# Products that nobody reads, put by TensorE into the bank that its next transposes overwrite

## The chip, the cores and the metric

One Trainium2 chip, one of its cores. The metric is the device time of one execution of the program in microseconds (us); the figure for a kernel is the median of its runs, and lower is better.

## What is computed

The input is 32 sequences of 512 tokens with 256 features, all in f32. Two layers run one after the other, each as `x = x + s * silu(ffn(...))`:

```
xn = layernorm(x)
s  = L0_attn(xn)        # global latent attention, then local windowed attention, with rope and qk norm
g  = silu(L0_ffn(xn))   # xn @ Hadamard, rounded to 4 bits per token, times ternary weights
x  = x + s * g
xn = layernorm(x)
s  = L1_attn(xn)        # linear recurrence with complex decay, plus a skip
g  = silu(L1_ffn(xn))   # top-1 mixture of 8 experts with a capacity
x  = x + s * g
```

The change touches the 4-bit rounding alone, or rather TensorE's wait for it: `xh = xn @ H`, a scale per token from the largest absolute value, `round(xh / scale)` clipped to -8..7, and these whole numbers are then multiplied by ternary weights.

## The kernel before

The program has two parts. The first is a software pipeline over the 32 sequences: in every turn of it eight stages work, each on a sequence of its own (`front` on the newest, then `attend_global`, `gating`, `between`, `attend_local`, `ending`, `back`, `recur`). Each engine has its own stream of instructions with these stages woven together by tables of ticks (`PLAN` for TensorE, `WHEN` for the others); `weave` takes the pieces in the order of their ticks. Turns -2 to 1 and the last ones are written out; the 28 between run in a loop whose body is two turns, an even and an odd one. The second part runs the experts over gathered rows and is not touched.

TensorE, VectorE, ScalarE and GpSimd meet through semaphores. Five banks of PSUM, `work[0]` to `work[4]`, serve all products but the scores. Who uses which bank, and in what order, is fixed by `BANK_OF`; a user waits until the one before it in that bank has been read (`taken`), and says when it has written (`made`). `keep_busy`, `bank`, `taken`, `free_at` and `used` in the code below speak of that.

The place of the change on TensorE is the piece with tick `qT` of `front` (lines 1020 to 1028). `front` transposes the normalized input (`xT`), projects it (`p0_0` to `p0_3`, L895 with `wqkv`) and multiplies it with the Hadamard matrix (`had0`, `had1`, L895 with `had`). VectorE rounds that in `quantize`: for each half a maximum (L1568), scales (L1570, L1571) and two products into `rounded` (L1573), which frees the bank of `had1`; then two passes over all of it (L1580, L1581), of which the second writes `q_int` and raises `q_int_ready`. TensorE, at tick `qT`, waits for `q_int_ready`, transposes `q_int` with eight bf16 matmuls into bank 0 (L1027), and raises `made("qT")`; VectorE copies the result to `q_intT` (L1584). The bank's user before `qT` is `had1`, and the one after it is `o0_0`, the output projection of the global attention (L895 with `wo`).

Woven into the same stretch are the pieces of other stages: the recurrence's inputs (`u1_0`, `u1_1`, L1055), the last steps of the global attention (scores L943, products with the probabilities L970, transposes of their sums L978), the transposes of `attn` (`a0_0`, `a0_1`, L885, which VectorE copies to `attnT` at L1533), and `o0_0`, `o0_1`. At `o1_0`, the local attention's output projection, the change has a second place (in `finish`).

Of the kernel before, what the change touches and what calls it, by code (L numbers as in the profile page):

```python
# [33 lines left out]
KT = D // P  # L34
# [47 lines left out]
def came(s, lag=1):  # L82

    return not isinstance(s, int) or s >= lag
# [149 lines left out]
def build_program(nc, a, out):  # L234
    ctx = ExitStack()
    with ctx:
        def sb(name, shape, dt=F32):
            return ctx.enter_context(nc.sbuf_tensor(name, [P] + shape, dt))
# [33 lines left out]
        ident = sb("ident", [P])  # L272
# [14 lines left out]
        bT = [sb(f"bT{c}", [KT, D]) for c in range(2)]  # L287
# [23 lines left out]
        qT = [sb(f"qT{k}", [H // 2, S], F16) for k in range(2)]  # L311
# [150 lines left out]
        def uses_before(name, s, plain=False):  # L462
            t = s - OFFSET_OF[name]
            uses = [(n, off) for n, off in BANK_USES[place(name)] if not (plain and n[0] == "O")]
            k = uses.index((name, OFFSET_OF[name]))
            if isinstance(s, int):
                return sum(turns_done(t, off) + (i < k and runs(t, off)) for i, (_, off) in enumerate(uses))
            return s * len(uses) + (k + sum(off for _, off in uses) - OFFSET_OF[name] * len(uses))

        def place(name):  # L470
            return BANK_OF[name]
# [7 lines left out]
        def bank(name):  # L479
            return work[place(name)]  # L480

        def made(name):
            return work_made[place(name)]

        def taken(name):
            return work_taken[place(name)]
# [4 lines left out]
        def taken_at(name, s):  # L491
            return uses_before(name, s) + 1

        def free_at(name, s):

            return uses_before(name, s)

        def used(name, s):
            return not isinstance(s, int) or uses_before(name, s) > 0

        def wait_taken(eng, s, *names, then=None):

            for name in names:
                if then is not None and place(then) == place(name) and not later(name, then, s):
                    continue
                if not any(place(o) == place(name) and before(name, o, s) for o in names):
                    eng.wait_ge(taken(name), taken_at(name, s))

        def before(name, other, s):

            if isinstance(s, int):
                return taken_at(name, s) < taken_at(other, s)
            return taken_at(name, NSEQ // 2) < taken_at(other, NSEQ // 2)

        def later(name, then, s):

            if isinstance(s, int):
                return not used(then, s) or taken_at(name, s) > free_at(then, s)
            return taken_at(name, NSEQ // 2) > free_at(then, NSEQ // 2)
# [342 lines left out]
        def _(pe):  # L862
            mm = pe.matmul
# [3 lines left out]
            for k in range(KT):  # L867
                last = mm(work[0][:, k * P:(k + 1) * P], downT[0:LAT, k * P:(k + 1) * P], ups[0:LAT, :],
                          start=True, stop=True)
# [8 lines left out]
            def transposes(s, src_at, names):  # L878

                for k, name in enumerate(names):  # L880
                    if used(name, s):
                        pe.wait_ge(taken(name), free_at(name, s))
                    w = bank(name)
                    for t in range(T):
                        last = pe.transpose(w[:, t * P:(t + 1) * P], src_at(t, k), ident[:, :])  # L885
                    last.then_inc(made(name), 1)

            def token_major(s, name, lhs, rhs, tiles, n):

                if used(name, s):  # L890
                    pe.wait_ge(taken(name), free_at(name, s))
                w = bank(name)
                for j, t in enumerate(tiles):
                    for k in range(len(lhs)):
                        last = mm(w[:, j * n:(j + 1) * n], lhs[k](t), rhs[k], start=(k == 0), stop=(k == len(lhs) - 1))  # L895
                last.then_inc(made(name), 1)

            def tok(buf, t):
                return buf[:, t * P:(t + 1) * P]

            def tiles(buf):
                return [lambda t, k=k: tok(buf[:, k, :], t) for k in range(KT)]
# [25 lines left out]
            def attend(s, b, kind):  # L928
# [28 lines left out]
                if kind == 0:  # L957
                    yield from finish(s, b, kind, LOCAL_AT)

            def weighted(s, b, kind, g, kb):  # L960

                n = g * T + kb
                name = f"O{kind}_{g}"
                pe.wait_ge(probs_masked.sem, probs_masked.at(s, kind, n + 1))
                if kb == 0 and used(name, s):
                    pe.wait_ge(taken(name), free_at(name, s))
                w = width(kind, kb)
                pr = probs_view(kind, kb)
                for j in range(GH):
                    last = mm(bank(name)[32 * j:32 * j + 32, kb * P:kb * P + w], v_sb[2 if kind else b][:, kb, 2 * (g // 2) + j % 2, :],  # L970
                              pr[:, j, :], start=(kb == 0), stop=(kb == T - 1), skip_group_check=(kind == 1))
                last.then_inc(pv_done.sem, 1)

            def to_tokens(s, kind, g):
                name = f"r{kind}_{g}"
                pe.wait_ge(taken(name), free_at(name, s))
                for t in range(T):
                    last = pe.transpose(bank(name)[:, t * P:(t + 1) * P], oT[g % 2][:, t * P:(t + 1) * P], ident[:, :])  # L978
                last.then_inc(made(name), 1)

            def finish(s, b, kind, tick):

                for n in range(LAG):
                    yield tick + STEP * n
                    weighted(s, b, kind, *STEP_ORDER[STEPS_A - LAG + n])
                yield tick + WHEN["t3"]
                to_tokens(s, kind, KVH - 1)
                yield TICK[f"a{kind}_0"]
                for g in (2, 3):
                    name = f"r{kind}_{g}"  # L990
                    pe.wait_ge(taken(name), taken_at(name, s))
                transposes(s, lambda t, k: attn[:, t, k * P:(k + 1) * P], [f"a{kind}_0", f"a{kind}_1"])
                for n in range(2):
                    yield TICK[f"o{kind}_{n}"]
                    if n == 0:
                        wait_taken(pe, s, *[f"a{kind}_{k}" for k in range(KT)], then=f"o{kind}_0")
                    token_major(s, f"o{kind}_{n}", tiles(attnT),
                                [wo[kind][:, k, :] for k in range(KT)], [2 * n, 2 * n + 1], D)

            def ending(s, b):  # L1000
                yield from finish(s, b, 1, 0)

            def project(s, kind, x, buf):
                for t in range(T):
                    yield TICK[f"p{kind}_{t}"]
                    if t == 0:
                        wait_taken(pe, s, *[f"{x}{k}" for k in range(KT)], then=f"p{kind}_0")
                    token_major(s, f"p{kind}_{t}", tiles(buf), [wqkv[kind][:, k, :] for k in range(KT)], [t], NQKV)

            def front(s, b):  # L1010
                yield TICK["xT0"]
                pe.wait_ge(xn_ready.sem, xn_ready.at(s))
                transposes(s, lambda t, k: xn[b][:, t, k * P:(k + 1) * P], ["xT0", "xT1"])
                yield from project(s, 0, "xT", xT)
                for n in range(2):
                    yield TICK[f"had{n}"]
                    if n == 0 and not came(s):
                        pe.wait_ge(rest_in, 16 * N_REST)
                    token_major(s, f"had{n}", tiles(xT), [had[:, k, :] for k in range(KT)], [2 * n, 2 * n + 1], D)
                yield TICK["qT"]  # L1020
                pe.wait_ge(q_int_ready.sem, q_int_ready.at(s))
                if used("qT", s):
                    pe.wait_ge(taken("qT"), free_at("qT", s))
                w = bank("qT")[:, :].bitcast(BF16)
                for j in range(KT * T):
                    k, t = j // T, j % T
                    last = pe.transpose(w[:, j * P:(j + 1) * P], q_int[:, t, k * P:(k + 1) * P], ident_bf[:, :])  # L1027
                last.then_inc(made("qT"), 1)
                yield from qk_transposes(s, 0)
# [888 lines left out]
```

## Time and profile before

| | |
|---|---|
| time, median of 3 runs | 4973.46 us (4972.61 to 4982.04) |
| time of the profiled execution | 4976.68 us |
| its span, first to last instruction | 4974.6 us |
| TensorE busy (PE) | 4247.7 us, 85% of the span |
| VectorE busy (DVE) | 3064.8 us, 62% |
| ScalarE busy (ACT) | 2320.2 us, 47% |
| GpSimd busy (POOL) | 2277.2 us, 46% |
| mean granted clock of TensorE | 0.912 of full speed |

The profile comes from one execution, which took 4976.68 us by the measure of the runs, 3.22 us over their median. Its span is what the trace can show; the 2.1 us around it belong to launch and end. A granted clock of 1.00 is 2.4 GHz and 0.50 is 1.2 GHz. In the timeline an `xN` behind a row merges N instructions that follow one another; the time in brackets is how long the engine had sat idle, and what ended it. An f32 product stands in the trace as two matmul records.

### The profile page before, as it was taken

The page shows a single profiled execution, that of the slowest core. Times are in us where ns is not written, and L with a number is a line of the kernel's source. Part 1 is how long each engine was busy: PE and PEld are TensorE (multiplying, and loading weights), DVE is VectorE, ACT ScalarE, POOL GpSimd, SP SyncE. Part 2 cuts the span into 40 slices and gives each one's busy share as a digit, 9 for nine tenths or more (in the row PEclk, how much of TensorE's full clock was granted, in tenths as well). Part 3 has the DMA queues.
Part 4 walks back from the last instruction along what each step waited for, and adds up shares of the span by engine and source line. Part 5 has one row for each costly group of instructions (what it writes and reads, how often), then busy time and mean ns, then how long its engine had stood idle before and what let it go on. Part 6 is the DMA issues. An engine that isn't in the chain of part 4 may idle for free. (4 is left out here: it accounts for less than half of the span.)

```text
span 4974.6 us, 82268 instructions
## 1 busy us (share of the span) xinstructions
PE 4247.7 (85%) x25352; PEld 2455.7 (49%) x25352; DVE 3064.8 (62%) x5652; ACT 2320.2 (47%) x5098; POOL 2277.2 (46%) x2578
## 2 busy tenths in 40 slices
PE   5888888888888888888888888888777999999997
PEld 3444444444444444444444444444444666666665
DVE  6577676766667676767666676767654443443333
ACT  4655454545555554545455455545421333333333
POOL 2445444544444444544444444444543545545554
PEclk8899888998989898989898898889888999999999
DMA  9100000000000000000000000100003445444442
GB/s 311 52 26 27 23 22 23 22 24 31 22 23 28 25 23 24 26 23 22 23 31 23 23 23 23 31 23 24 21 22 112 138 124 143 120 121 117 125 131 72
DMA packets 238021, 279.53 MB, mean 56 GB/s; under 512 B 33549, under 2 KB 216911, under 8 KB 237520
## 3 DMA queue, kind: packets, MB, share of 16 engines
q1 hardware_dynamic: 202192, 197.48, 13.1%
q0 software_dynamic: 35328, 75.89, 5.8%
q8 instruction: 251, 4.11, 0.3%
q14 instruction: 250, 2.05, 0.1%
HBM read 167.43 MB, written 126.75 MB: 59 GB/s over the span
## 5 line engine op out<-in xcount | busy, mean ns | idle before, releaser
L1233 ACT ACTIVATE probs_all<-score 128x384 f32<-128x384 f32 (+2 forms) x2560 | 1112.4, 503 | 1087.4 <-PE score L943 1085.2
L771 POOL TENSOR_SCALAR_AFFINE_SELECT probs_all<-probs_all 128x512 f32<-128x512 f32 x1024 | 731.2, 714 | 1879.5 <-ACT probs_all L1233 1820.5
L970 PE MATMUL work<-probs_all,v_sb 128*32 128x192 f32 (+4 forms) x8192 | 685.6, 404 | 111.2 <-issue 93.5
L943 PE MATMUL score<-qT,kT 64*128 64x384 f16 (+2 forms) x2560 | 572.1, 363 | 222.6 <-ACT probs_all L1233 215.4
L943 PEld LDWEIGHTS score<-qT,kT 64*128 64x128 f16 x2560 | 160.2, 94 | 731.2 <-ACT probs_all L1233 369.8
L895 PE MATMUL work<-wo,attnT 128*128 128x256 f32 x1024 | 301.8, 447 | 106.5 <-DVE attnT L1533 106.5
L778 POOL TENSOR_SCALAR_AFFINE_SELECT probs_all<-probs_all 128x512 f32<-128x512 f32 (+1 forms) x512 | 344.3, 672 | 66.2
L970 PEld LDWEIGHTS work<-probs_all,v_sb 128*32 128x32 f32 x8192 | 169.0, 112 | 338.2 <-issue 273.3
L1055 PE MATMUL work<-zT,bT 128*128 128x512 f32 x512 | 278.8, 683 | 53.4 <-DVE xT L1573 52.9
L895 PEld LDWEIGHTS work<-wo,attnT 128*128 128x128 f32 x1024 | 216.0, 222 | 165.4 <-issue 121.5
L1146 PE MATMUL work<-qx,probs_all 128*128 128x256 f32 x1280 | 281.4, 380 | 4.9 <-DVE probs_all L1863 2.9
L1146 PE MATMUL work<-ropetmps,probs_all 128*128 128x256 f32 x1280 | 281.4, 380 | 4.9 <-DVE probs_all L1863 3.0
L1360 ACT ACTIVATE probs_all<-score 128x512 f32<-128x512 f32 x160 | 95.5, 597 | 388.8 <-PE score L1133 388.8
L1146 PEld LDWEIGHTS work<-qx,probs_all 128*128 128x128 f32 x1280 | 241.6, 190 | 43.7 <-issue 11.7
L1146 PEld LDWEIGHTS work<-ropetmps,probs_all 128*128 128x128 f32 x1280 | 241.6, 190 | 43.6 <-issue 11.6
L1521 DVE RECIPROCAL rden<-work 128x16 f32<-128x16 f32 x256 | 64.0, 250 | 290.6 <-PE work L978 289.5
L1863 DVE TENSOR_SCALAR probs_all<-score 128x512 f32<-128x512 f32 x80 | 55.3, 692 | 302.8 <-PE score L1133 302.8
L895 PE MATMUL work<-wqkv,xT 128*128 128x384 f32 x512 | 236.8, 594 | 0.9 <-DVE xT L1555 0.9
L736 POOL TENSOR_TENSOR ropetmps<-qk,rope 128x640 f32<-128x640 f32 x128 | 200.4, 1587 | 53.7 <-ACT v_sb L1196 41.4
L895 PE MATMUL work<-wqkv,yT 128*128 128x384 f32 x512 | 221.0, 558 | 1.5 <-DVE attnT L1533 0.9
L1133 PE MATMUL score<-xT,qT 128*128 128x512 f32 x480 | 212.9, 593 | 3.8 <-DVE xT L1788 3.8
L1133 PE MATMUL score<-zT,qT 128*128 128x512 f32 x480 | 212.9, 593 | 3.8 <-DVE zT L1788 3.0
(262 smaller groups left out, 8271.0 us busy)
## 6 DMA issues: line engine op xcount, KB each, us to landing
slots<-zeros SPq DMA_DIRECT2D x72, 520.0 KB, 9.1
x_in<-in_x SPq DMA_DIRECT2D x32, 512.0 KB, 4.3
x<-in_x SPq DMA_DIRECT2D x32, 512.0 KB, 3.8
kept_x<-x SPq DMA_DIRECT2D x32, 512.0 KB, 2.9
kept_s<-s_out SPq DMA_DIRECT2D x32, 512.0 KB, 3.1
xn<-slots SPq DMA_DIRECT2D x20, 520.0 KB, 4.0
qk<-slots SPq DMA_DIRECT2D x20, 520.0 KB, 4.0
qT<-in_W SPq DMA_DIRECT2D x8, 1024.0 KB
```

The lines of the kernel that those rows point to most:

```text
L736: ins = pool.tensor_tensor(ropetmp[2 + j][:, :, :].rearrange("p t (h d) -> p t h d", h=H + KVH), pairs[:, :, :, :, part], table, ALU.mult)
L771: tri = pool.affine_select(out=pr[:, :, 0:P], in_=pr[:, :, 0:P], compare_op=ALU.is_ge, fill=0.0, base=0, pattern=[[0, GH], [1, P]], channe ...
L778: tri = pool.affine_select(out=pr[:, :, WIN:w], in_=pr[:, :, WIN:w], compare_op=ALU.is_ge, fill=0.0, base=-1, pattern=[[0, GH], [-1, n]], ...
L895: last = mm(w[:, j * n:(j + 1) * n], lhs[k](t), rhs[k], start=(k == 0), stop=(k == len(lhs) - 1))
L943: mm(score[c % 3][:, 0:heads * w].rearrange("p (h w) -> p h w", h=heads), kT[kind][rows_, kb, g // 2, :], qT[kind][rows_, at:at + heads, k ...
L970: last = mm(bank(name)[32 * j:32 * j + 32, kb * P:kb * P + w], v_sb[2 if kind else b][:, kb, 2 * (g // 2) + j % 2, :], pr[:, j, :], start= ...
L1055: last = mm(w[:, :], bT[c][:, k, h * P:(h + 1) * P], zT[:, k, :], start=(k == 0), stop=(k == KT - 1))
L1133: last = mm(o, w1[b][:, k, f * P:(f + 1) * P], rowsT[nb][:, k, :], start=(k == 0), stop=(k == KT - 1))
L1146: last = mm(opsum[m][:, (t % 2) * D:(t % 2 + 1) * D], hidden[:, f, t * P:(t + 1) * P], w2[b][:, f, :], start=(f == 0), stop=(f == FT - 1))
L1233: f(pr[:, h0:h0 + 2 * heads - 1:2, :], score[chunk % 3][:, 0:heads * w].rearrange("p (h w) -> p h w", h=heads), ACT.Exp, scale=HD ** -0.5) ...
L1360: f(hidden[:, g, :], ring[g % 4][:, :], ACT.Relu).then_inc(relu_a.sem, 1)
L1521: chained(chain, v.reciprocal(rden[g % 2][:, :, :], w[:, :, :, HD]))
```

## The change

TensorE gets a helper, `keep_busy`, which waits until a bank is free and then writes products of the identity with `bT[0]` (128x512, f32) into it. Nobody reads them: the next real use of the bank starts its groups anew. It is called at two places: once per sequence ahead of the transposes of `q_int`, for every sequence but the first, and three times ahead of `o1_0` where that bank is not one of the two that hold the transposes of `attn`. At `qT` the wait for the bank now stands ahead of the wait for `q_int_ready`.

```diff
+            def keep_busy(s, name, n):
+
+                if used(name, s):
+                    pe.wait_ge(taken(name), free_at(name, s))
+                for _ in range(n):
+                    mm(bank(name)[:, :], ident[:, :], bT[0][:, :, :].rearrange("p k d -> p (k d)"), start=True, stop=True)
...
                     if n == 0:
+                        if kind and place(f"o{kind}_0") not in [place(f"a{kind}_{k}") for k in range(KT)]:
+                            keep_busy(s, f"o{kind}_0", 3)
                         wait_taken(pe, s, *[f"a{kind}_{k}" for k in range(KT)], then=f"o{kind}_0")
...
                 yield TICK["qT"]
+                if came(s):
+                    keep_busy(s, "qT", 1)
+                elif used("qT", s):
+                    pe.wait_ge(taken("qT"), free_at("qT", s))
                 pe.wait_ge(q_int_ready.sem, q_int_ready.at(s))
-                if used("qT", s):
-                    pe.wait_ge(taken("qT"), free_at("qT", s))
```

TensorE at tick `qT` in a turn of the loop, the kernel before (`work0` is bank 0, `work_taken0` its semaphore):

```order
L970 MATMUL work2<-probs_all,v_sb2 32x192 [waits work_taken2]
L970 MATMUL work2<-probs_all,v_sb2 32x192 x3
L1023 REGISTER_ALU [waits q_int_ready]
L1027 MATMUL work0<-ident_bf,q_int 128x128 [waits work_taken0]
L1027 MATMUL work0<-ident_bf,q_int 128x128 x7
```

The same place of the changed kernel (its lines are up to 11 higher):

```order
L977 MATMUL work2<-probs_all,v_sb2 32x192 [waits work_taken2]
L977 MATMUL work2<-probs_all,v_sb2 32x192 x3
L901 REGISTER_ALU
L903 MATMUL work0<-bT0,ident 128x512 [waits work_taken0]
L1038 MATMUL work0<-ident_bf,q_int 128x128 [waits q_int_ready]
L1038 MATMUL work0<-ident_bf,q_int 128x128 x7
```

One product stands between the last piece of attention and the transposes; the bank's wait has moved to it, and `q_int_ready` is waited for by the first transpose.

TensorE at `o1_0` in a turn of the loop, the changed kernel (`wo1` marks `o1_0`, into bank 0):

```order
L895 MATMUL work4<-ternT,q_intT 128x256 [waits work_taken4]
L895 MATMUL work4<-ternT,q_intT 128x256 x3
L507 REGISTER_ALU
L891 REGISTER_ALU [waits work_taken1]
L895 MATMUL work0<-wo1,attnT 128x256 [waits work_taken0]
L895 MATMUL work0<-wo1,attnT 128x256 x3
```

Nothing was added here: `a1_0` and `o1_0` both lie in bank 0, so the condition is false, and this place reads as it did before.

## Rows read from the trace of the kernel before

**Rows 1.** The page, part 1: busy time, share of the span, instructions.

```profile
PE 4247.7 (85%) x25352; PEld 2455.7 (49%) x25352; DVE 3064.8 (62%) x5652; ACT 2320.2 (47%) x5098; POOL 2277.2 (46%) x2578
```

**Rows 2.** The waits of PE: total us, times, longest.

```profile
PE score L943 <- ACT probs_all L1233: 215.4, 168, 4.3
PE work L895 <- DVE attnT L1533: 107.4, 33, 4.3
...
PE work L1027 <- DVE q_int L1581: 73.0, 31, 12.3
```

**Rows 3.** Timeline of PE, 857 to 872 us: start, us, engine, line, what.

```profile
857.09 0.62 PE L1027 MATMUL work<-ident_bf,q_int 128*128 128x128 bf16 x8 [1.49 <-DVE q_int L1581]
...
859.40 0.33 PE L943 MATMUL score<-qT,kT 64*128 64x384 f16 x1
...
860.37 0.53 PE L970 MATMUL work<-probs_all,v_sb 128*32 128x192 f32 x8
864.61 3.06 PE L895 MATMUL work<-wo,attnT 128*128 128x256 f32 x8 [3.70 <-DVE attnT L1533]
...
871.69 0.53 PE L970 MATMUL work<-probs_all,v_sb 128*32 128x192 f32 x8
```

**Rows 4.** Timeline of PE one turn later, 967 to 982 us.

```profile
967.14 0.62 PE L1027 MATMUL work<-ident_bf,q_int 128*128 128x128 bf16 x8 [1.97 <-DVE q_int L1581]
...
970.79 0.50 PE L943 MATMUL score<-qT,kT 64*128 64x384 f16 x2
971.22 0.53 PE L970 MATMUL work<-probs_all,v_sb 128*32 128x192 f32 x8
974.66 3.63 PE L895 MATMUL work<-wo,attnT 128*128 128x256 f32 x8 [2.91 <-DVE attnT L1533]
...
981.74 0.53 PE L970 MATMUL work<-probs_all,v_sb 128*32 128x192 f32 x8
```

**Rows 5.** Windows 0.7 to 3.7 us behind both: busy by engine, PEclk, DMA.

```profile
857.79:860.79 3.00, 2.62 (x28) 1.36 (x26) 2.97 (x4) 1.75 (x6) 0.89 (x3) 1.00 0.03 8
967.84:970.84 3.00, 3.00 (x20) 1.83 (x18) 2.97 (x4) 1.39 (x4) 0.43 (x2) 0.50 0.00 0
```

**Rows 6.** Timeline of DVE in the turn of rows 4.

```profile
961.36 0.88 DVE L1573 TENSOR_SCALAR xT<-work,sc 128x256 f32<-128x256 f32 x2
...
966.01 1.00 DVE L1581 TENSOR_SCALAR q_int<-xT 128x1024 bf16<-128x1024 f32 x1
...
972.64 0.69 DVE L1584 COPY q_intT<-work 128x512 f32<-128x512 f32 x1
973.25 1.28 DVE L1533 COPY attnT<-work 128x512 f32<-128x512 f32 x2
```

**Rows 7.** Timeline of PE: four records of f32 128x512, at both clocks.

```profile
615.29 1.98 PE L1055 MATMUL work<-zT,bT 128*128 128x512 f32 x4
619.18 3.39 PE L1055 MATMUL work<-zT,bT 128*128 128x512 f32 x4 [1.90 <-DVE xT L1573]
```

**Rows 8.** Timeline of PE: starts of the `q_int` transposes in eight turns.

```profile
1085.89 0.28 PE L1027 MATMUL work<-ident_bf,q_int 128*128 128x128 bf16 x2 [1.47 <-DVE q_int L1581]
...
1652.42 0.28 PE L1027 MATMUL work<-ident_bf,q_int 128*128 128x128 bf16 x2 [1.49 <-DVE q_int L1581]
...
1772.65 0.34 PE L1027 MATMUL work<-ident_bf,q_int 128*128 128x128 bf16 x3 [2.01 <-DVE q_int L1581]
...
2003.94 0.45 PE L1027 MATMUL work<-ident_bf,q_int 128*128 128x128 bf16 x5 [1.49 <-DVE q_int L1581]
...
2232.32 0.45 PE L1027 MATMUL work<-ident_bf,q_int 128*128 128x128 bf16 x5 [1.49 <-DVE q_int L1581]
...
2462.23 0.45 PE L1027 MATMUL work<-ident_bf,q_int 128*128 128x128 bf16 x5 [1.96 <-DVE q_int L1581]
...
2573.61 0.28 PE L1027 MATMUL work<-ident_bf,q_int 128*128 128x128 bf16 x2 [1.56 <-DVE q_int L1581]
...
2694.23 0.45 PE L1027 MATMUL work<-ident_bf,q_int 128*128 128x128 bf16 x5 [2.01 <-DVE q_int L1581]
```

## The prediction

> **What bounds the kernel now.** I began with the page's busy shares and with the list of TensorE's waits. TensorE is busy 85% of the span [rows 1], so its idle time looks dear. The change aims at one wait of that list, the transposes of `q_int` behind VectorE: 73.0 us over 31 waits, the longest 12.3 us of which lies in the first turn, before anything is filled [rows 2]. The other place that the diff names, ahead of `o1_0`, issues no instruction, as the order shows, and counts for nothing below.
>
> Next I read the timeline of two turns around the wait, and the granted clock behind it. Call the start of the transposes zero. In one turn the wait was 1.49 us, and the 3.0 us that follow ran at a clock of 1.00 (2.4 GHz). In the turn after it the wait was 1.97 us, and the same stretch ran at 0.50 (1.2 GHz) [rows 3 to 5]. So TensorE's clock can fall behind this wait, after an idle stretch of 1.97 us and not after one of 1.49 us. In the 27 turns from 396 to 3387 us, 10 show 0.50 in that stretch and 17 show 1.00, and the 10 are those with waits of 1.96 to 2.03 us; rows 5 hold one of each.
>
> What the reader is to see is how the two turns go on. At full clock TensorE reaches the second pair of scores at +2.31 us (859.40 less 857.09), and at half clock at +3.65 us (970.79 less 967.14) [rows 3, 4]. It is 1.34 us behind there. But then TensorE waits in both turns for VectorE's copy of `attnT`, 3.70 us in the fast one and 2.91 us in the slow one, and starts the `wo` product at +7.52 us in both (864.61 and 974.66). At +14.60 us (871.69 and 981.74) both start the same product with the probabilities, equal to the hundredth [rows 3, 4]. What TensorE lost at half clock came out of its next wait. The bound of this stretch is VectorE, which is busy for 2.97 of 3.00 us in both windows [rows 5], and its copies come in its own order: `q_intT` at 972.64, `attnT` at 973.25 [rows 6], that is +5.50 and +6.11 us. The second copies what TensorE had transposed before +3.65 us even at half clock, since its scores start behind those transposes. So there are 2.46 us (6.11 less 3.65) of room.
>
> **The change part by part.**
>
> *The added product.* It is one f32 product of 128x512, two records. Four such records took 1.98 us at full clock and 3.39 us at half clock [rows 7], so two take 0.99 or 1.70 us. There are 31 of them, one for each sequence but the first: 30.7 us of TensorE's time at full clock, 52.7 us at half. I take 0.99 us, since the wait's start is at full clock in nearly all turns. It starts where the wait now starts, 1.47 to 2.03 us ahead of zero [rows 3, 4, 8], and so ends 0.48 us or more ahead of zero. The cover is VectorE's work on `q_int`, which does not look at TensorE. At half clock the product would pass the shortest wait by 0.23 us, a tenth of the room of 2.46 us. Term: 0, with bounds of 0 and, if no room existed, 52.7 us.
>
> *The moved wait.* The wait for bank 0 now comes first. It asks for VectorE's reading of `had1`, whose last two products start at 961.36 and last 0.88 us [rows 6]. They are over by 962.24, and the wait for `q_int` begins at 965.17 (967.14 less 1.97), 2.93 us later. Behind it on TensorE stand the same transposes as before. Term: 0. In the first sequence the two waits only change places.
>
> *The clock behind the wait.* The idle stretch shrinks from about 2.0 to about 1.0 us, and from 1.5 to 0.5 us. The trace has the stretch at full clock after an idle time of 1.49 us, so I expect the 10 slow stretches to become fast ones. Each gives TensorE 1.34 us at +2.31 us; the wait for `attnT` takes all of it back by +7.52 us. Term: 0, with bounds of 0 and -13.4 us (10 x 1.34).
>
> By the Trainium skill, page "TensorE: Matmul & The Clock Gate", section "Terms", throttled time costs that time multiplied by one less the granted share. By it, 10 stretches of 3.0 us at 0.50 would give back 15 us and the forecast would be 4961.7 us; the equal starts at +14.60 us in rows 3 and 4 speak against charging this to the turn.
>
> *Who else could feel it.* The product reads `ident` and `bT`, which nobody writes in the turns, and signals nobody. ScalarE and GpSimd get their scores up to 1.34 us earlier in 10 turns, as they do now in the other 17. No DMA and no other queue is moved.
>
> The sum is 0 against the profiled execution's 4976.68 us. That execution lies 3.22 us above the median of the runs, 4973.46 us, so I forecast **4974 us** for the median of the changed kernel.
>
> **The rivals.**
>
> *A. The slow stretch does cost the turn (faster).* Then the 10 turns give 13.4 us: 4974 - 13.4 = 4960.6 us. For it: the even turn that starts at 2462.23 with a slow stretch behind its 1.96 us takes 111.38 us, against 110.05 us for the one at 857.09 without [rows 3, 4, 8]. Against it: the turns between, some 9 us longer, go the other way. The one at 967.14 with a slow stretch takes 118.75 us, the one at 1652.42 without takes 120.23 us [rows 4, 8]; and both kinds are level at +14.60 us. What differs comes later in the turn. Chance 5%.
>
> *B. The product ends late and holds up the transposes (slower).* The place is bank 0 at tick `qT`. The mechanism is that `q_intT` or `attnT` is copied later on VectorE, and with it `o0_0`. It decides once the product ends more than 2.46 us behind zero; its own price is 1.70 us at most, in waits of 1.47 us or more. If it were not covered in any turn, 31 x 0.99 = 30.7 us would come on top: 4974 + 30.7 = 5004.7 us. Chance 4%.
>
> *C. The turns change length because slow stretches elsewhere shift.* Turns are not equally long: a pair took 228.38 us (2003.94 to 2232.32) or 232.00 us (2462.23 to 2694.23) [rows 8], and between them lies nothing but where in the turn TensorE runs at half clock. If the fill pushed the 14 pairs of the loop all to one kind, measured from 230.2 us halfway between, that would be 14 x 1.8 = 25 us either way: 4949 or 4999 us. Against it: the fill moves no wait that ends a turn, and turns with and without the slow stretch are in step at +14.60 us, so later stretches fall where they do now. Half a shift, 12 us, would already count. Chance 8%, half of it to each side, and a quarter of it under 0.2%.
>
> *D. The change doesn't do what it says.* For the second place this is certain. For the first it would mean that the clock falls all the same behind 1.0 us of idle time; the time would be the same 4974 us, so it shares the forecast's number.
>
> **How the numbers follow.** The forecast, with D inside, has 83%; A has 5%, B 4%, C 8%. A measurement of this kernel can tell about 0.2%, or 10 us: the three runs before already span 9.4 us. Faster by over 0.2% gets A and 3 points of C, so 0.08. Slower gets B and 3 points of C, and one point for a run as high as the 4982 us of before: 0.08. The same gets the rest, 0.84. The range has to hold the spread of the runs around the forecast and lean to A's number without reaching it: 4964 to 4986 us, which leaves out A, B and the far ends of C.
>
> **What the profile of the changed kernel would show.** A new group of 62 records, `work` from `bT` and `ident`, about 0.6 us each. The wait ahead of the transposes falls from 73.0 us to about 42 us (31 x 0.99 less). The stretch behind them shows 1.00 in nearly all turns, and the mean granted clock rises from 0.912 to about 0.915: 10 stretches of 3.0 us at half clock are 15 us of 4975. TensorE's wait for `attnT` grows from 107.4 us by about 10 x 0.79 us (3.70 less 2.91), to 115 us. Turns stay between 109 and 121 us, and the product behind `o0` starts 14.60 us after the transposes. It would be wrong if that 14.60 us moved, if the wait for `attnT` did not grow while the clock rose, or if the transposes were released by TensorE's own product instead of `q_int`.

## The result, and the profile after

| | time, median | ratio to before |
|---|---|---|
| before, 5 runs beside it | 4972.72 us | |
| changed kernel, 5 runs | 4932.36 us (4929.04 to 4944.91) | 0.992, interval 0.9905 to 0.9935 |
| forecast | 4974 us (4964 to 4986) | |

The changed kernel is 0.8% faster, and lies below the range. The profiled execution took 4929.04 us, its span is 4926.6 us, 48.0 us less than before. It is the fastest of its five; between the medians lie 40.4 us.

The wait that the change fills went as forecast. The timeline of TensorE around the transposes in the changed kernel, in the turn that answers to [rows 4]:

```profile
954.64 1.13 PE L903 MATMUL work<-bT,ident 128*128 128x512 f32 x2
956.13 0.62 PE L1038 MATMUL work<-ident_bf,q_int 128*128 128x128 bf16 x8 [0.36 <-DVE q_int L1592]
...
959.48 0.53 PE L977 MATMUL work<-probs_all,v_sb 128*32 128x192 f32 x8
963.72 3.78 PE L895 MATMUL work<-wo,attnT 128*128 128x256 f32 x8 [3.71 <-DVE attnT L1544]
...
970.80 0.53 PE L977 MATMUL work<-probs_all,v_sb 128*32 128x192 f32 x8
```

The product takes 1.13 us, 0.36 us of the wait is left, and `q_int` still releases the transposes. (L977 here, and L976 in e4 and e6, is L970 of the kernel before.) The clock behind them no longer falls (windows 0.7 to 3.7 us behind the transposes, the first of this turn; columns as in [rows 5]):

```profile
956.83:959.83 3.00, 2.56 (x28) 1.36 (x26) 2.96 (x4) 1.68 (x6) 0.89 (x3) 1.00 0.00 0
507.00:510.00 3.00, 2.55 (x28) 1.36 (x26) 2.96 (x4) 1.72 (x6) 0.43 (x2) 1.00 0.00 0
```

All 27 such windows show 1.00, where 17 did before. And the gain is eaten by the next wait, as forecast: 3.71 us for `attnT`, and the product behind `o0` starts at +14.67 us (970.80 less 956.13), against +14.60 before. This stretch gave nothing. Here is where the time went: the waits of TensorE in the changed kernel, beside [rows 2],

```profile
PE work L895 <- DVE attnT L1544: 116.3, 33, 3.9
PE work L977 <- issue: 64.1, 13, 5.7
...
PE work L1038 <- DVE q_int L1592: 32.1, 30, 12.4
```

and one row of the same list of the kernel before that the prediction had left out:

```profile
PE work L970 <- issue: 93.5, 26, 5.3
```

"Issue" is time in which the engine waited for nothing that the profile shows. There were 26 such waits and there are 13, and 29.4 us less. They stand at the products with the probabilities that open the body of the loop, right behind its jump back. The kernel before has two of them in each turn with a jump (timeline of TensorE, the turn of [rows 4]):

```profile
1000.29 0.53 PE L970 MATMUL work<-probs_all,v_sb 128*32 128x192 f32 x8
1000.95 0.66 PE L978 MATMUL work<-ident,oT 128*128 128x128 f32 x4
1006.78 0.84 PE L970 MATMUL work<-probs_all,v_sb 128*32 128x192 f32 x3 [5.17 <-issue]
1010.06 0.86 PE L970 MATMUL work<-probs_all,v_sb 128*32 128x192 f32 x5 [2.44 <-issue]
```

The changed kernel has one (timeline of TensorE, the turn that answers to it):

```profile
989.84 0.66 PE L985 MATMUL work<-ident,oT 128*128 128x128 f32 x4
996.17 0.87 PE L977 MATMUL work<-probs_all,v_sb 128*32 128x192 f32 x8 [5.67 <-issue]
```

The second wait is gone: eight product records run on where three did. The pages differ at one more row, the instruction queue q8 (packets, MB, share), of the kernel before

```profile
q8 instruction: 251, 4.11, 0.3%
```

and of the changed one:

```profile
q8 instruction: 238, 3.90, 0.3%
```

13 packets fewer for 13 jumps back, and 16.4 KB each (4.11 MB by 251). The same list by windows of 1 us shows when they come. In the kernel before, at the jump shown, the windows 1004 to 1005 and 1007 to 1008 us hold one each:

```profile
q8 instruction: 1, 0.02, 6.4%
...
q8 instruction: 1, 0.02, 8.9%
```

In windows of 0.1 us they stand at 1004.0 and 1007.2 us, and TensorE goes on at 1006.78 and 1010.06 us, 2.8 and 2.9 us later. In the changed kernel they stand at 992.9 and 996.6 us, the first in the one wait, the second when TensorE is at work again. So it is at every jump: each of the 26 waits of the kernel before and each of the 13 of the changed one has one packet of q8 from 3.7 to 1.8 us ahead of its end.

So my theory after the result was **placement**: TensorE's instructions come in pieces of 16.4 KB; the first instruction of the loop stood just ahead of the border of such a piece, so each jump brought a piece with only a few instructions of use, and TensorE waited again for the next one. The three products ahead of the loop moved its start past the border. The rival was **clock**: that the product's effect on the granted clock shortens the turn after all.

### The profile page after: what moved, and what is told of

Read it like the earlier page. It is cut to its first block and busy times, and to the rows that moved or that the text cites. A ratio compares the mean times of both kernels' runs of the same rounds, so it can differ in the third digit from the quotient of the medians.

```text
span 4926.6 us, 82389 instructions
## 1 busy us (share of the span) xinstructions
PE 4248.8 (86%) x25414; PEld 2452.5 (50%) x25414; DVE 3065.5 (62%) x5652; ACT 2318.9 (47%) x5098; POOL 2275.8 (46%) x2578
## 5 line engine op out<-in xcount | busy, mean ns | idle before, releaser
L977 PE MATMUL work<-probs_all,v_sb 128*32 128x192 f32 (+4 forms) x8192 | 669.0, 401 | 82.0 <-issue 64.1
L977 PEld LDWEIGHTS work<-probs_all,v_sb 128*32 128x32 f32 x8192 | 166.1, 111 | 295.7 <-issue 231.7
L1532 DVE RECIPROCAL rden<-work 128x16 f32<-128x16 f32 x256 | 64.1, 250 | 281.3 <-PE work L985 280.2
```

The source lines that it names most:

```text
L1532: chained(chain, v.reciprocal(rden[g % 2][:, :, :], w[:, :, :, HD]))
```

## The experiments

Each was timed in five rounds beside the kernel before, which had a median of 4975.58 us beside e1 to e4 and of 4974.59 us beside e5 to e8. The expectations of e1 and e2 speak of five written-out sequences with a product; the trace of e2 holds six records, so they are three, all ahead of the loop.

**e1: the product in the loop, none ahead of it.** The start of the loop stands where it stood.

```diff
-                if came(s):
+                if not isinstance(s, int):
                     keep_busy(s, "qT", 1)
```

> The product ahead of the q_int transposes only in the 28 sequences that the loop handles, none in the five that are written out (three of them ahead of the loop). The loop body is the changed kernel's, but its first instruction stands where it stood before. Theory placement (the gain is the second issue wait behind the loop's jump, gone because the three products ahead of the loop moved the loop's first instruction): about 4973 us, an issue wait of 1.9 to 2.5 us behind three records of the first product with the probabilities in every turn with a jump, and 250 or so packets on instruction queue q8. Theory clock (full clock behind the wait shortens the turn): 28 of 31 products are there, so about 4936 us, and the second issue wait gone.

Measured: 4973.53 us, ratio 0.9997 (0.9986 to 1.0007). The same time as before. The timeline of TensorE at the jump has both waits, and q8 carried 251 packets:

```profile
1006.43 0.84 PE L977 MATMUL work<-probs_all,v_sb 128*32 128x192 f32 x3 [4.69 <-issue]
1009.72 0.86 PE L977 MATMUL work<-probs_all,v_sb 128*32 128x192 f32 x5 [2.44 <-issue]
```

Yet the clock behind the transposes did what it does in the changed kernel (one window of e1, 1.00; none of the 27 shows 0.50):

```profile
968.10:971.10 3.00, 2.55 (x28) 1.36 (x26) 2.97 (x4) 1.69 (x6) 0.89 (x3) 1.00 0.00 0
```

This is the forecast's case, alone: 28 filled waits, the slow stretches gone, TensorE's wait for `attnT` up to 115.4 us, and no time gained. The clock theory, which asked for 4936 us, falls.

**e2: the product ahead of the loop alone, none in it.** `isinstance(s, int)` holds for the sequences that are written out.

```diff
-                if came(s):
+                if isinstance(s, int) and came(s):
                     keep_busy(s, "qT", 1)
```

> The product only in the five written-out sequences, three of them ahead of the loop; none in the loop. Theory placement: about 4932 us, no second issue wait, about 238 packets on q8, while the stretch behind the q_int wait still shows 0.50 in some ten turns of the loop. Theory clock: 5 of 31 products, so about 4966 us or more.

Measured: 4943.51 us, ratio 0.9925 (0.9909 to 0.9941), 238 packets. The interval overlaps that of the changed kernel (0.9905 to 0.9935), with no wait filled in any turn of the loop. 13 of the 27 stretches behind the transposes ran at half clock, more than before (a window of e2):

```profile
848.50:851.50 3.00, 3.00 (x20) 1.88 (x18) 2.97 (x4) 1.39 (x4) 0.43 (x2) 0.50 0.04 8
```

**e3: the same products, 8 columns wide.**

```diff
-                    mm(bank(name)[:, :], ident[:, :], bT[0][:, :, :].rearrange("p k d -> p (k d)"), start=True, stop=True)
+                    mm(bank(name)[:, 0:8], ident[:, :], bT[0][:, 0, 0:8], start=True, stop=True)
```

> The changed kernel with its products 8 columns wide in place of 512: the same instructions at the same places, but nearly no time filled. Theory placement: about 4932 us. Theory clock: about 4973 us, with 0.50 behind the q_int wait in some ten turns.

Measured: 4936.59 us, ratio 0.9929 (0.9907 to 0.9952). The gain is there with narrow products too, though 8 of 27 stretches ran at half clock. They were not quite as small as expected: a record still took 0.28 us at the median, and the wait for `q_int` fell to 54.0 us.

**e4: nine satisfied waits ahead of the loop in the kernel before, no product.** Nine, since a product is two matmuls and two weight loads in the trace, so three are twelve instructions, and each takes over a wait that was an instruction of its own. Only TensorE's stream is edited.

```diff
+            if eng in padded:
+                for _ in range(9):
+                    eng.wait_ge(setup_in, 16 * N_LOAD)
+                    alone(eng)
             with eng.Fori(1, NSEQ // 2 - 1) as i:
...
+            padded.append(pe)
             pipeline(pe, front, gating, lambda s, b: attend(s, b, 0), between, lambda s, b: attend(s, b, 1), ending, back, recur)
```

> The kernel before with nine instructions on TensorE ahead of the loop that each wait for a semaphore that has long been reached: as many as three products add there. No product at all. Theory placement: about 4932 us, no second issue wait, about 238 packets on q8. Theory clock: 4973 us. A third theory, that the moved wait for q_int_ready (now at the transposes) lets TensorE's sequencer run ahead, also gives 4973 us here.

Measured: 4941.76 us, ratio 0.9926 (0.9913 to 0.9938), 238 packets. Instructions that do nothing give a gain that cannot be told from that of the changed kernel, which also ends the third theory, of the moved wait. The queue that loses packets is q8 again, so it is TensorE's. The waits of TensorE in e4 show the `q_int` wait as long as before, and the issue waits as few as in the changed kernel but for one of 0.7 us where the loop is entered:

```profile
PE work L1033 <- DVE q_int L1588: 74.9, 31, 11.8
PE work L976 <- issue: 67.5, 14, 5.9
```

**e5: one product, for the second sequence alone.** Three places in place of nine (four instructions, one wait taken over).

```diff
-                if came(s):
+                if isinstance(s, int) and s == 1:
                     keep_busy(s, "qT", 1)
```

> One product, for the second sequence alone, ahead of the loop: by the program's count the loop's first instruction moves by 3 places where the changed kernel moves it by 9. The second issue wait of the kernel before stood behind three product records and their three weight loads, six visible instructions. Theory placement: the border is not passed, about 4973 us, about 251 packets on q8, and the second wait stands nearer to the jump, behind one or two product records in place of three. If any added instruction ahead of the loop were enough: about 4935 us.

Measured: 4975.82 us, ratio 1.0001 (0.9991 to 1.0011), 251 packets. The timeline of TensorE at a jump of e5:

```profile
1001.20 0.52 PE L977 MATMUL work<-probs_all,v_sb 128*32 128x192 f32 x1 [4.75 <-issue]
1004.48 0.87 PE L977 MATMUL work<-probs_all,v_sb 128*32 128x192 f32 x7 [2.76 <-issue]
```

One record stands ahead of the second wait, where the kernel before has three. By the theory the border stands still, and the loop's start has moved toward it by two matmuls and their weight loads, about the three places expected. So not any added instruction helps; three places move the second wait, and nine end it.

**e6: 128 satisfied waits in place of nine.**

```diff
-                for _ in range(9):
+                for _ in range(128):
```

> The kernel before with 128 satisfied waits ahead of the loop in place of nine: the loop's first instruction then stands near the middle of what one packet of q8 brings. Theory placement, in the form that a second wait comes only where the first packet behind the jump runs out before the next one is there: no second wait or one under 1 us, about 4935 to 4950 us (the waits themselves take a few us once), though the loop may touch one packet more (about 251). If the number of packets itself set the time: about 4973 us.

Measured: 4952.58 us, ratio 0.9961 (0.9948 to 0.9974), above what was expected. The page has 251 packets again, and the waits of TensorE

```profile
PE work L976 <- issue: 77.3, 14, 13.7
```

hold one of 13.7 us, once, where the loop is entered and the 128 waits stand. Without it 63.6 us are left, as in the changed kernel. Less that, the median is 4938.9 us. The timeline at a jump has one wait:

```profile
1012.09 0.86 PE L976 MATMUL work<-probs_all,v_sb 128*32 128x192 f32 x8 [5.23 <-issue]
1012.89 1.03 PE L949 MATMUL score<-qT,kT 64*128 64x512 f16 x3
```

So the 13 extra packets cost nothing by themselves that this run can tell. This fits the theory's second form, that a second wait comes only where the first piece behind a jump runs out before the next one is there.

**e7: the changed kernel with four turns in the loop's body, seven rounds in place of fourteen.**

```diff
-            with eng.Fori(1, NSEQ // 2 - 1) as i:
-                turn(i * 2, 0)
-                turn(i * 2 + 1, 1)
+            with eng.Fori(1, NSEQ // 4) as i:
+                for j in range(4):
+                    turn(i * 4 + (j - 2), j % 2)
```

> The changed kernel with a loop body of four turns and seven rounds in place of two turns and fourteen, on all engines: half as many jumps back. Theory placement: every jump costs its turn about 5.7 us (115 to 117 us against 109.6 to 111.3 us), so seven fewer give about 40 us: 4893 us. If the cost hung on the amount of code fetched and not on the jump: about 4932 us.

Measured: 4904.04 us, ratio 0.9861 (0.9847 to 0.9875). It beats both kernels. The issue waits behind jumps, in the waits of TensorE, are down to six:

```profile
PE work L977 <- issue: 31.1, 6, 5.8
```

That is 33.0 us less than in the changed kernel (64.1). The time fell by 29 us, as the ratios have it ((0.992 - 0.9861) x 4974.6), and not by the 40 I had expected. The price of a jump held: the seven turns that lost theirs went from 116.1 to 110.6 us on their mean, 39 us in all. But the 13 turns that had no jump in either kernel became longer by 0.85 us on their mean (110.96 against 110.11 us, from the starts of the transposes), and the six that kept theirs by 0.6 us (116.5 against 115.9 us). That takes back 15 us; why they did is not shown.

**e8: e7's loop on e4, with no product at all.** The edit is that of e7, made to the kernel of e4:

```diff
             if eng in padded:
...
-            with eng.Fori(1, NSEQ // 2 - 1) as i:
+            with eng.Fori(1, NSEQ // 4) as i:
```

> Four turns per round as in e7, nine satisfied waits ahead of the loop, and no product at all: whether the products are worth anything beside it. Theory placement: equal to e7, about 4893 us, within 0.2%. Theory clock: slower than e7 by 14 us or more.

Measured: 4909.99 us, ratio 0.9868 (0.9854 to 0.9882), against e7's 0.9861 (0.9847 to 0.9875). The intervals overlap nearly whole, though 11 of 27 stretches behind the transposes ran at half clock here and none in e7. The products are worth nothing that these runs can tell; the 6 us between the medians are within their spread.

## Why the prediction was wrong

**The wait and the product: right.** The forecast put the fill at 0.99 us in waits of 1.47 us or more, and at no cost. It took 1.13 us in the turn shown, and the wait shrank from 73.0 to 32.1 us (42 forecast). Two things make up most of the 9.9 us between: 4.0 us moved to a row of the product's own, in the second sequence, where it waits for its bank, and 31 x 0.14 us are the product's greater length. In e1 the fill alone moved the time by -0.03%, -0.14 to +0.07%.

**The clock and the wait for `attnT`: right.** The ten slow stretches are gone, and the wait grew from 107.4 to 116.3 us (115 forecast). Rival A falls by e1, and by e2 from the other side. By the Trainium skill, page "TensorE: Matmul & The Clock Gate", section "Terms", throttled time costs that time multiplied by one less the granted share, by estimate 15 us here; e1 shows the stretches gone and no such gain, since TensorE waits for VectorE behind them. (The prediction took these 15 us off the profiled execution; off its own forecast of 4974 us they give 4959 us and not 4961.7.)

**What failed: "No DMA and no other queue is moved."** That step of the sum, on who else could feel the product, counted readers, writers, signals, ScalarE and GpSimd, and put everything else at nothing without a row for it. It left out the instruction stream. Queue q8 did move, from 251 to 238 packets, and the term that stood at 0 was some -29 us of issue waits. The added instructions shift everything behind them, and here the start of the loop, by nine places. The row was on the list that I read: 93.5 us of issue waits, third in length, 26 of them where a loop with 14 rounds jumps back 13 times. Two to a jump is what should have been asked about. The prediction even noted that every other turn is "some 9 us longer" and did not ask why; the two waits of 5.17 and 2.44 us in the turn at 967.14 are most of it. None of the signs that the prediction named for being wrong could have told: the 14.60 us moved by 0.07 alone, the wait for `attnT` grew with the clock, and `q_int` still released the transposes.

**The sum as it would have been right.** The issue waits fell by 29.4 us, 61% of the 48.0 us between the spans. The other 18.6 us are what is left, and no run shows one cause for all of them. The same subtraction leaves 3.1 us in e2 (30.8 less 27.7), 24.5 us in e3 (51.6 less 27.1) and -7.3 us in e4 (18.7 less 26.0), though all three lost the second wait; and e4's own runs go from 4925.80 us, at a mean granted clock of 0.920, to 4957.99 us at 0.909. So part of the 18.6 us is the execution that was profiled.

Part lies in the clock behind the jump, where two idle stretches were followed by more time at half clock than one. In the 24 us from the first record behind a jump's first wait, the granted clock was 0.74 or 0.75 on the mean of the 13 jumps with two waits (before, e1, e5), and 0.80 to 0.86 with one (changed kernel, e2, e3, e4, e6). One pair of turns as an example: in the turn at 1652.42 the clock from 35 to 56 us behind the transposes was 0.59 before (windows of the kernel before)

```profile
1687.42:1708.42 21.00, 13.96 (x64) 5.49 (x64) 3.33 (x12) 9.37 (x29) 3.24 (x6) 0.59 0.09 26
```

and 0.67 in the turn of the changed kernel that answers to it:

```profile
1670.00:1691.00 21.00, 16.12 (x80) 6.58 (x81) 3.28 (x12) 12.04 (x34) 3.81 (x7) 0.67 0.08 26
```

Of the 2.16 us by which TensorE was busier there, 1.94 us are the second wait of that turn, so the busy time says little of the clock.

**Rival C** had the turns change length with the pattern of slow stretches. Turns did change, from 119.6 us to 116.0 us on the mean of the 13 with a jump, but 2.3 us of that are the wait that vanished (29.4 by 13), and not a pattern that the fill had shifted: with no fill at all these turns took 117.1 us in e4 and 115.8 us in e6. The mean granted clock, forecast at 0.915, came out at 0.921 in the changed kernel and at 0.915 in e1, where the fill works alone.

**The mechanism.** The traces show packets of 16.4 KB on the instruction queue, and behind each jump back a wait of 4.4 to 6.2 us for which the profile shows no releaser. Where the target stands a few instructions ahead of a border (before, e1, e5), a second wait of 1.9 to 2.8 us follows; where it stands behind the border by a little (changed kernel, e2, e3, e4) or by much (e6), none. By the Trainium skill, page "Runtime: NRT & Kernel Launch", section "Instruction fetch mechanics", an engine's instructions are refilled in blocks of 16 KiB, fetched ahead in sequence, and a taken branch to a block that is not held makes the engine wait for that block. The trace agrees, with its packets of 16.4 KB and its wait at every jump. That the border is the one between such blocks is argued from this, from the packet counts and from the packet ahead of the end of each wait; no row shows an instruction's address.

## What to carry to other kernels

An edit ahead of a loop moves the loop's code. Before a gain is put down to what the edit computes, put the same number of instructions there that do nothing: e4 gave 0.7% of the 0.8% that way, and e1, the edit without the shift, gave none. In the list of waits, "issue" rows at a loop's first instructions were the price of its jump here, and two to a jump meant that its target stood badly; a body of twice the length halved them (e7, 1.4% under before). And a clock that rose in a stretch which then waits for another engine was worth nothing (e1).

## What the runs showed of the hardware that was not expected

Nine instructions without work, ahead of a loop of 14 rounds, were worth 33.8 us (4975.58 less 4941.76); the three places of e5 were worth nothing. A jump back cost TensorE 4.4 to 6.2 us of idle time each, and the granted clock of the 24 us behind that wait was 0.74 to 0.86 on its mean over the jumps, against 0.909 to 0.925 over the whole span. The fetched volume says little: e6 fetches 13 packets more than e4 and, but for its own 13.7 us, takes the same time.
